# A four-layer graph network: first-layer normalisation inside the edge loop, one outer product on ScalarE, message reads of 256 rows

### Which function is being tuned?

```python
# layer 0 (2 and 3 alike): weights of every edge from a small network, means at the target
h = silu(edge_scalars @ (Wfc1 / sqrt(FC_IN)));  w = h @ (Wfc2 / sqrt(FC_H))
f0, f1 = x0 @ Wl1_0 * a * inv8, einsum('num,uv->nvm', x1, Wl1_1) * a[..., None] * inv32
e0, e1 = f0[edge_src], f1[edge_src]
...
return sc + alpha * conv
# layer 1: messages summed at node `row`, then products of node features and sums
msg = concatenate([m0, m1.reshape(e, 96)], axis=-1)
agg = segment_sum(msg, row, num_segments=n);  a0, a1 = agg[:, :64], agg[:, 64:].reshape(n, 32, 3)
u0 = einsum('nu,nv,uvw->nw', xs, a0, Wu_ss) * INV64 + einsum('nui,nvi,uvw->nw', xv, a1, Wu_vv) * (...)
u1 = einsum('nu,nvi,uvw->nwi', xs, a1, Wu_sv) * ... + einsum('nui,nv,uvw->nwi', xv, a0, Wu_vs) * ...
...
x = _layernorm(x + layer(x))        # after each of the four layers
```

### Which lines change?

Three things change. Layer 0 joins `HEADS`, so its layernorm and the rows of layer 1's table are made within the edge loop for 20 blocks, and the publish stage that follows handles 5 blocks in place of 25. Piece 0 of the outer products moves from VectorE to ScalarE, which makes 64 activations of 64 columns for each block in place of 48. The messages are read in transfers of 256 rows (two rows in each partition) with four semaphores of each kind in place of 512 rows with two; compares and groups of matmuls are of 256 rows too, and the 16 tiles of buffer are the same. Some semaphores are merged or moved, with no other effect.

```diff
+HB = BT // 2
-HEADS = (2,)
+HEADS = (0, 2)
...
-        hot = attr2[:, :, :].rearrange("p a (j n) -> p a j n", j=BT)
+        hot = attr2[:, :, :].rearrange("p a (x j n) -> p (a x) j n", x=2, j=HB)
+        rows4 = gathered[:, :, :, :].rearrange("p h (x j) c -> p (h x) j c", x=2)
...
@@ sync engine, the reads
-                            for a in range(2):
-                                row = nc.s_assert_within(start + (i * READ + a * (BT * P)), 0, T * P + BT * P,
+                            for a in range(4):
+                                row = nc.s_assert_within(start + (i * READ + a * (HB * P)), 0, T * P + 3 * HB * P,
...
                                 sp.wait_ge(q["mm_done"][a], g + 1)
                                 sp.sem_inc(go, 1)
                                 sp.wait_ge(q["rows_in"][a], g * 16 + 16)
                                 sp.sem_inc(go, 1)
-                                sp.dma_start(gathered[:, ds(g % 2 * 2 + a, 1), :, :].rearrange("p o j c -> p (o j c)"),
-                                             msgs[ds(row, BT * P), :].rearrange("(p j) c -> p (j c)", p=P))\
+                                sp.dma_start(rows4[:, ds(g % 2 * 4 + a, 1), :, :].rearrange("p o j c -> p (o j c)"),
+                                             msgs[ds(row, HB * P), :].rearrange("(p j) c -> p (j c)", p=P))\
                                     .then_inc(q["rows_in"][a], 16)
@@ GpSimd, ahead of its outer products
                         pool.wait_ge(z["read"], b + 2)
                         held()
+                        pool.wait_ge(z["ax"], b + 2)
+                        held()
@@ ScalarE, outer
-                        for p in (1, 2, 3):
+                        for p in range(4):
                             for u in range(16):
@@ TensorE, read
-                            for a in range(2):
+                            for a in range(4):
                                 pe.wait_ge(q1["hot_ready"][a], g + 1)
-                                for j in range(BT):
+                                for j in range(HB):
                                     last = mm(banks[0][:, 256:256 + D], hot[:, a, j, :],
-                                              gathered[:, ds(g % 2 * 2 + a, 1), j, 0:D].rearrange("p o c -> p (o c)"),
+                                              rows4[:, ds(g % 2 * 4 + a, 1), j, 0:D].rearrange("p o c -> p (o c)"),
                                               start=False, stop=False)
@@ VectorE, read and outer
+                    dve.wait_ge(z["ax"], b + 1)
                     v.tensor_scalar(node_id[:, :], iota[:, :], blk128[:, ds(b, 1)], None, ALU.add).then_inc(z["nid"], 1)
...
-                        for a in range(2):
+                        for a in range(4):
...
-                                            .broadcast_to([P, BT, P]),
+                                            .broadcast_to([P, HB, P]),
...
-                def outer(b):
-                    dve.wait_ge(z["ax"], b + 2)
-                    for p in range(1):
-
-                        dve.wait_ge(z["zT_ps"], b * NG + 2 * p + 2)
-                        v.tensor_tensor(zs[:, p, :].rearrange("p (u v) -> p u v", v=S),
-                                        cols(x_all, b, 16 * p, 16).unsqueeze(2).broadcast_to([P, 16, S]),
-                                        cols(conv_all, b, 0, S).unsqueeze(1).broadcast_to([P, 16, S]), ALU.mult)\
-                            .then_inc(z["z_s"], 1)
```

More of the change, by code:

```diff
@@ L318, in gnn_kernel @@
             for n, k in (("got", BT),) + (tuple((n, 2) for n in (
-                    "nodes_in", "hit_ready", "coef_ready", "fold_done", "fold_ready", "step_done",
-                    "rows_in", "hot_ready", "mm_done")) if l == 1 else (("s2_ready", 2), ("node_done", 2))):
+                    "nodes_in", "hit_ready", "coef_ready", "fold_done", "fold_ready", "step_done")) +
+                                      (("rows_in", 4), ("hot_ready", 4), ("mm_done", 4)) if l == 1 else (("s2_ready", 2), ("node_done", 2))):
                 sems[l][n] = [sem(f"{n}{j}_{l}") for j in range(k)]
@@ L325, in gnn_kernel @@
         lsem = {n: sem("l_" + n) for n in ("xs", "xT_ps", "xT", "own_ps", "own", "out_ps", "row", "stored",
-                                           "ang_in", "ang_out", "var_in", "var_out")}
+                                           "var_in", "var_out")}
         ln_own = sem("ln_own")
         psem["stored"] = [sem(f"p_stored{k}") for k in range(U)]
-        bsem = {n: sem("b_" + n) for n in ("nid", "agg_ps", "ax", "acc", "out", "axT_ps", "axT", "y_ps", "y_used", "z_s", "z_a", "z_v", "read", "zT_ps", "zT",
+        bsem = {n: sem("b_" + n) for n in ("nid", "agg_ps", "ax", "acc", "out", "axT_ps", "axT", "y_ps", "y_used", "z_a", "z_v", "read", "zT_ps", "zT",
                                            "z_mm", "done")}
-        ssem = {n: sem("s_" + n) for n in ("zero", "filled", "cnt", "off_ps", "set_in", "set_ps")}
+        ssem = {n: sem("s_" + n) for n in ("zero", "filled", "set_in", "set_ps")}
         final = sem("final")
@@ L837, in sine @@
                     def sine(c):
-                        act.wait_ge(lsem["ang_in"], c + 1)
+                        act.wait_ge(nsem["func_in"], c + 3)
                         nc.scalar.activation(small[:, 8:10, ds(c, 1)], small[:, 6:8, ds(c, 1)], ACT.Sin)\
-                            .then_inc(lsem["ang_out"], 1)
+                            .then_inc(nsem["func_out"], 1)
                     vb = headed(l)
@@ L910, in _ @@
                 if l == 2:
-                    act.wait_ge(r["func_in"], l + 1)
+                    act.wait_ge(r["func_in"], l + 1 + EARLY)
                     nc.scalar.activation(small[:, 8:10, EARLY:NB], small[:, 6:8, EARLY:NB], ACT.Sin).then_inc(r["func_out"], 1)
@@ L963, in _ @@
                     barrier(act, "act")
-                act.wait_ge(r["func_in"], l + 1 + (l >= 2))
+                act.wait_ge(r["func_in"], l + 1 + (1 + EARLY) * (l >= 2))
                 lo = NB - 3 if l == 3 else EARLY if l in HEADS else 0
@@ L1214, in _ @@
                 if l == 0:
-                    pe.wait_ge(ssem["cnt"], 1)
+                    pe.wait_ge(ssem["set_in"], 7)
                     mm(banks[6][:, 0:NB], lower[:, :], cnt[:, :], start=True, stop=True)
-                    mm(banks[6][:, NB:2 * NB], ones[:, :], cnt[:, :], start=True, stop=True).then_inc(ssem["off_ps"], 1)
+                    mm(banks[6][:, NB:2 * NB], ones[:, :], cnt[:, :], start=True, stop=True).then_inc(ssem["set_ps"], 1)
                 if l == 1:
@@ L1229, in transposed @@
                             if q % 2 == 0:
[L1230 to L1233, removed]
+                                pe.wait_ge(z["z_a"], b * 4 + q // 2 + 1)
                         else:
@@ L1518, in read @@
                             v.tensor_tensor(hot[:, a, :, :],
-                                            gathered[:, ds(g % 2 * 2 + a, 1), :, D:MW].rearrange("p o j c -> p (o j) c")
-                                            .broadcast_to([P, BT, P]),
-                                            node_id[:, :].unsqueeze(1).broadcast_to([P, BT, P]), ALU.is_equal)\
+                                            rows4[:, ds(g % 2 * 4 + a, 1), :, D:MW].rearrange("p o j c -> p (o j) c")
+                                            .broadcast_to([P, HB, P]),
+                                            node_id[:, :].unsqueeze(1).broadcast_to([P, HB, P]), ALU.is_equal)\
                                 .then_inc(q1["hot_ready"][a], 1)
-                def outer(b):
-                    dve.wait_ge(z["ax"], b + 2)
-                    for p in range(1):
-                        dve.wait_ge(z["zT_ps"], b * NG + 2 * p + 2)
-                        v.tensor_tensor(zs[:, p, :].rearrange("p (u v) -> p u v", v=S),
-                                        cols(x_all, b, 16 * p, 16).unsqueeze(2).broadcast_to([P, 16, S]),
-                                        cols(conv_all, b, 0, S).unsqueeze(1).broadcast_to([P, 16, S]), ALU.mult)\
-                            .then_inc(z["z_s"], 1)
                 def update(b):
@@ L1567, in bilinear @@
                 with dve.Fori(1, NB) as b:
-                    outer(b - 1)
                     read(b)
@@ L1571, in bilinear @@
                     update(b - 1)
-                outer(NB - 1)
                 dve.sem_inc(z["read"], 1)
@@ L1704, in angle @@
                         step(v.tensor_scalar(col(6), col(2), 3.1415925, -3.1415925, ALU.min, ALU.max))
-                        v.tensor_scalar(col(7), col(6), 0.5, None, ALU.mult).then_inc(lsem["ang_in"], 1)
+                        v.tensor_scalar(col(7), col(6), 0.5, None, ALU.mult).then_inc(nsem["func_in"], 1)
                     def gated(c):
@@ L1711, in gated @@
                         step = steps(upd_own, c * 5 + NB * 5)
-                        dve.wait_ge(lsem["ang_out"], c + 1)
+                        dve.wait_ge(nsem["func_out"], c + 3)
```

(8 more changed lines are left out.)

### Where does the old version spend its time?

One profiled execution on the slowest core, in us unless ns is written; L12 is line 12 of the kernel. 1 busy time (PEld: TensorE's weight loads), 2 busy tenths in 40 slices (PEclk: granted clock), 3 DMA queues, 4 the chain that ended last, 5 costly groups with the idle time before them and its releaser, 6 DMA issues.

```text
span 5372.8 us, 113845 instructions
## 1 busy us (share of the span) xinstructions
PE 4207.8 (78%) x22938; PEld 2549.7 (47%) x22939; DVE 2846.2 (53%) x8004; ACT 2025.4 (38%) x6652; POOL 3390.2 (63%) x3399
## 2 busy tenths in 40 slices
PE   3888888878666666658888877888888878888888
PEld 2444444444455555546666653334344344444554
DVE  5465666653333333336666664555555545555554
ACT  1333333333222222235555552344444433444443
POOL 0777777752777777732233334777777657777776
PEclk8889888988877777789999987898888889999999
DMA  2222222222222222233333312222222222232222
GB/s 75 71 71 71 71 72 71 71 64 98 79 80 79 79 79 79 79 103 94 97 96 96 94 49 56 69 71 71 71 71 71 66 55 71 72 73 72 72 73 69
DMA packets 317442, 406.13 MB, mean 76 GB/s; under 512 B 124984, under 2 KB 228136, under 8 KB 317240
## 3 DMA queue, kind: packets, MB, share of 16 engines
q0 software_dynamic: 156288, 267.35, 18.9%
q1 hardware_dynamic: 155542, 135.00, 9.2%
q10 hardware_dynamic: 5538, 3.00, 0.3%
HBM read 319.26 MB, written 85.77 MB: 75 GB/s over the span
## 4 chain that ended last, share of the span: by engine, by line
POOL 18%; issue 15%; PE 8%; DMA 7%; DVE 3%; DVEq 2%; SPq 1%; ACT 1%; POOLq 1%; ACTq 0%
POOL gathered L641 14%; DMA gathered<-msgs 4%; DMA idx_slot<-in_src_t 3%; POOL aggT L679 2%; POOL aggT L672 2%; PE ps L1253 1%; PE ps L1084 1%; PE ps L1066 1%; PE ps L1284 1%; PE ps L1241 1%; PE ps L1077 1%; PE ps L1028 1%; PE ps L1058 0%; DVEq L339 0%; DVEq L343 0%
## 5 line engine op out<-in xcount | busy, mean ns | idle before, releaser
L641 POOL DMA_INDIRECT gathered<-table,idx_slot x2448 | 2338.5, 955 | 1011.9 <-issue 990.2
L886 ACT ACTIVATE ebuf<-ps,mask_k 128x96 f32<-128x96 f32 (+1 forms) x3030 | 752.8, 340 | 988.7 <-PE ps L1077 969.4
L623 POOL DMA_INDIRECT msgs<-gathered,idx_slot x808 | 788.2, 976 | 362.8 <-issue 177.7
L1084 PE MATMUL ps<-ebuf 128*128 128x448 f32 (+1 forms) x1512 | 816.5, 624 | 212.4 <-DVE ebuf L1759 99.1
L1783 DVE TENSOR_TENSOR ebuf<-ps,gathered 128x256 f32<-128x256 f32 x606 | 257.1, 424 | 1027.9 <-POOLq L639 922.4
L1066 PE MATMUL ps<-w,hidT 64*128 64x192 f32 (+1 forms) x4872 | 724.4, 361 | 5.6 <-ACT hidT L758 5.0
L1066 PEld LDWEIGHTS ps<-w,hidT 64*128 64x128 f32 (+1 forms) x4872 | 539.7, 197 | 348.0 <-issue 262.8
L1788 DVE TENSOR_TENSOR ebuf<-ps,gathered 128x384 f32<-128x384 f32 x1212 | 613.7, 548 | 0.0
L1077 PE MATMUL ps<-ebuf 128*32 128x320 f32 x4848 | 460.2, 452 | 181.0 <-DVE ebuf L1793 180.5
L1058 PE MATMUL ps<-attr,w 128*128 128x256 f32 (+1 forms) x1224 | 520.8, 509 | 37.6 <-DMA attr<-in_a8T 15.6
L672 POOL TENSOR_TENSOR aggT<-x_all,conv_all 128x1024 f32 x75 | 142.1, 1923 | 588.5 <-DVEq L1570 579.5
(11 more groups left out here) (341 smaller groups left out, 5415.0 us busy)
## 6 DMA issues: line engine op xcount, KB each, us to landing
gathered<-msgs SPq DMA_DIRECT2D x244, 322.0 KB, 3.1
gathered<-table,idx_slot POOLq DMA_INDIRECT x2448
ebuf<-table SPq DMA_DIRECT2D x202, 75.0 KB
msgs<-gathered,idx_slot POOLq DMA_INDIRECT x808, 2.4
table<-ebuf SPq DMA_DIRECT2D x25, 400.0 KB, 2.3
attr<-in_a16T SPq DMA_DIRECT2D x408, 16.0 KB
attr<-in_a8T SPq DMA_DIRECT2D x408, 8.0 KB
table<-row_out SPq DMA_DIRECT2D x75, 80.0 KB, 1.6
```

Of the source, the lines that this page charges most:

```text
L623: pool.indirect_dma_start(msgs[:, :], bass.IndirectOffsetOnAxis(ap=idx_slot[:, s0:s0 + 1], axis=0), gathered[:, h, j, :], None).then_inc(q ...
L641: pool.indirect_dma_start(gathered[:, h, j, 0:D], None, table[l][:, :], bass.IndirectOffsetOnAxis(ap=idx_slot[:, h * BT + j:h * BT + j + 1 ...
L886: last = nc.scalar.activation(stage[:, a, c1:c1 + V * m].rearrange("p (m c) -> p m c", c=V), win_chunks[:, c0:c0 + step * (m - 1) + 1:step ...
L1084: mm(ps_node[:, 0:wagg], s2[:, a, :], stage[:, a, 0:wagg], start=False, stop=False)\
```

### How fast was the old version?

| | before |
|---|---|
| median of 3 runs, us | 5363.39 (5355.65 to 5367.04) |
| profiled execution: its own time, us | 5376.01 |
| profiled execution: span, us | 5372.8 |
| granted TensorE clock, mean | 0.884 |
| busy share of PE / DVE / ACT / POOL | 78% / 53% / 38% / 63% |
| line 641, gathers: count, busy us | 2448, 2338.5 |
| line 1253, read matmuls: count, busy us, mean ns | 1952, 328.3, 317 |
| line 558, message reads: count, KB, median us to landing | 244, 322.0, 3.1 |

### What was predicted before the run?

Prediction: GpSimd's gathers pace layer 0's edge loop; in the bilinear stage TensorE's read waits on VectorE's chain, with ScalarE as cap. 5363 - 33 (layer 0 and publish) - 65 (bilinear) = 5265 us, range 5215 to 5320 us.

### What happened to the run time?

New time over old: 0.9942, so faster.

The changed kernel takes 5333.68 us (median of 6 runs, 5331.85 to 5338.92) against 5367.76 us before (median of 6, 5355.65 to 5371.09): a ratio of 0.9942, 95% interval 0.9929 to 0.9955. That is 34 us, about a third of the 98 us forecast, and above the forecast range of 5215 to 5320 us.

What follows compares the result with a forecast made beforehand.

Steps and rivals of the forecast that it cites:

- 33 us from layer 0's layernorm within the edge loop: Layer 0 and publish: 68 us saved in publish less 35 us charged to the edge loop leaves 33 us gain.
- 65 us from the bilinear stage: Bilinear stage: reads begin about 2.5 us earlier, last piece ends sooner; 2.7 us for each of 24 blocks, 65 us.
- Publish shorter by 68 us: Publish stage after layer 0: about 100 us for 25 blocks; 20 blocks moved out at 3.4 us give 68 us.
- 35 us paid back in the edge loop: Layer 0's edge loop: TensorE over 90% busy and ScalarE's function switches cost 1.7 us for each of 20 blocks, 35 us.
- VectorE's outer product off the path: Bilinear stage: without its 1.23 us, and with the first compare half as long, read matmuls start about 1.8 us earlier.
- A shorter last piece: End of a block's read in the bilinear stage: the last piece takes less time from landing to end; within the 2.7 us.
- ScalarE as the cap: Bilinear stage: 64 activations take about 15.4 us against 10.83 us for 45, just inside the shortened read.

Runs made afterwards that it cites:

- first change alone: The kernel before with only `HEADS = (0, 2)` and its merged semaphores, outer products and reads as before: 5329.89 us, ratio 0.9913.

### Why was the prediction wrong?

The forecast was 98 us in two terms: 33 us from layer 0's layernorm within the edge loop, 65 us from the bilinear stage. The measured gain was 34 us. The first change alone gained 43 us, more than the 33 forecast for it; the bilinear stage gained nothing and became 10 us longer.

**Main cause of the gain.** With the first change alone the kernel took 5329.89 us against 5373.22 us before, ratio 0.9913, no worse than with all three changes (0.9942). With all three the time from layer 0's last gather to layer 1's first scatter fell from 116.6 to 44.0 us, and the edge loop grew by 24.6 us.

**Publish shorter by 68 us: right.** 20 blocks at 3.4 us each were forecast; from its first normalised block to the first scatter it took 100.3 us before and 32.4 us after. What GpSimd starts at 1294 us is layer 1's first scatter and not a gather, as the prediction has it; the length of the stage does not change by that.

**35 us paid back in the edge loop: right in kind, too high.** It was 24.6 us, and 30.3 us with the first change alone. TensorE was to rise over 90% busy from 83%, with 5 us more in a block; it rose to 87%, 33 us for all the early blocks together. Some 11 us of it are twenty stalls of GpSimd of 0.3 to 1.8 us each over the usual 0.30 us, and 12.6 us are one gap at the end, where the store of the last early block stands in the sync engine's program ahead of the last index transfer. The sync engine waited 17.9 us for ScalarE at this store. That the store's place causes the gap is read from this wait and the order of the issues in the trace; no run tested it. Layer 2 of the kernel before has the like of it, 11.33 us at 4293 us. ScalarE's switches between functions were there as forecast, two per block:

```profile
L839 ACT ACT_TABLE_LOAD x20 | 25.7, 1283 | 0.3
L879 ACT ACT_TABLE_LOAD x20 | 25.7, 1283 | 0.3
```

These two groups of the changed kernel's layer 0 add 51.4 us to ScalarE (times 20, mean 1283 ns), and it had that time to spare. The Trainium skill, page "ScalarE: Activation LUTs", section "What ACT_TABLE_LOAD costs", gives about 1283 ns for a load; the trace agrees.

**65 us from the bilinear stage: this is the step that failed.** The forecast was that the reads begin about 2.5 us earlier and that a block gains 2.7 us. A block with a full read, which is all but the last two, took 34.23 us before and 34.18 us after, a gain of 0.05 us. Two parts of the step were wrong. The first transfer that the read sets off was issued 6.9 us after the block's update before and 5.5 us after, in the mean: 1.4 us earlier and not 2.5. And from that issue to GpSimd's start it then took 13.6 us and not 12.4, which ate the rest. The prediction took for granted that transfers of half the size would carry rows at the old rate. They did not. Before, two transfers of 512 rows were in flight, landing in 3.1 us, and 1024 rows took 3.6 us. In transfers of 256 rows the sync engine's own instructions set the pace, 0.88 us from one issue to the next and 1.25 us at the turn of its loop, 3.88 us for 1024 rows. The mean distance of all blocks, the short last ones with them, went from 33.16 to 33.31 us, not to 30.5. That the issue is the limit is shown by two runs: with two increments of a semaphore fewer for each transfer this distance fell to 32.23 us and the time to 5310 us, with four more it rose to 35.89 us and the time to 5403 us. With half of the messages not read, so that each transfer carried half of the bytes, it was 32.90 us. A smaller part, 0.2 us of a block, is GpSimd's own: it starts 0.75 us after VectorE's last compare begins and not 0.56 us, and in between stands the wait for one more semaphore that the change put there.

The Trainium skill, page "Perfetto Trace Analysis", section "What 'DMA-bound' means", names the sequencer that issues the transfers as one of the things a kernel bound by DMA can be bound on. The two runs and the chain of waits agree. By that section such a sequencer's track is solid with DMA instructions, and here the measurement differs: the DMA instruction takes 0.34 us of every 0.88 us, and the rest is other instructions of the loop. The same page, section "DMA Optimizations", says that splitting transfers may let a task end sooner where the DMA engines are mostly idle. Here their busy share in the stage was 0.33, and splitting alone cost 0.12 us per block.

The larger transfers would not have saved the forecast either. With the reads back at 512 rows and the other changes kept a full block took 34.06 us, and with 512-row transfers but compares and matmuls of 256 rows 34.13 us: there the landings, two in flight at 3.1 to 3.6 us, held the pace. So the cost of the split as such is small (0.12 us per block); what failed is the gain, because the reads were paced by transfers before and after. Transfers of 512 rows with more than two in flight were not tried.

**VectorE's outer product off the path, 1.23 us per block: mis-sized.** The prediction had the read matmuls start 1.8 us earlier by this and by the shorter first compare (1.23 us and half of 0.69 us are 1.6 us). From the block's update to the first read matmul it was 4.7 us before and 4.15 us after in the mean of the full blocks: 0.56 us earlier. The sync engine's first transfer came another 0.8 us earlier, since the first group has four matmuls in place of eight. The part up to the node numbers went from 2.87 to 2.57 us, 0.3 us, since 1.7 us of other work, mostly two register loads on VectorE, had run beneath the outer product and now stand bare. What the move is worth is seen with the reads at 512 rows: a full block took 34.06 us with it and 34.22 us without, 0.16 us less.

**A shorter last piece: right, but off the path.** TensorE began the products 0.55 us after GpSimd's start and not 1.55 us after it, and then waited 1.20 us for GpSimd's outer product where it had waited 0.22 us. GpSimd starts when VectorE has finished the read; a faster TensorE does not bring it forward.

**ScalarE as the cap: right for a full read, and missed at the end.** 15.4 us were forecast for 64 activations and 15.38 us measured, inside the read. But the last two blocks' activations have a short read or none beside them, and there each set of 64 delays the products by what it is longer than 48 (15.37 against 11.56 us). From GpSimd's start in the last block but one to the last update it was 45.1 us before and 53.8 us after; with the reads put back to 512 rows 52.8 us, and with the first change alone 45.3 us. The prediction put nothing down for this. It is 8.7 of the 10 us that the stage became longer, and more than the move gained in all full blocks (3.4 us). The rest of the loss at the end, 2.8 us, lies in publish for layer 2 and stays open.

### What carries over to other kernels?

Before splitting a transfer, read what lies between two issues in the chain of waits: if a landing stands there, smaller transfers with more in flight look free, but the issuing engine's instructions per transfer (here 0.88 us with 256 rows) become the next limit, so work out rows per microsecond under both. Where that engine is the limit, every helper instruction in its loop costs its own time times the transfers on the path: leaving out two increments for each transfer made this stage 26 us shorter, where the split and the moved outer product together had made it 10 us longer. An instruction taken off an engine is worth only what does not reappear beneath it: look for register loads and waits that it covered. And look at the last turns of a loop by themselves: work that hides behind a transfer in every full block is bare where the transfers run out, and a mean over all blocks mixes the two.

### What did the runs show of the hardware?

- A semaphore increment that is an instruction of its own on the sync engine cost 0.06 us in front of a transfer (four took 0.24 us). Four of them for each transfer made the bilinear stage 62 us longer. Leaving out two that rode on waits saved 0.11 us for each transfer.
- A transfer of 161 KB landed in 2.3 us, of 322 KB in 3.1 us and of 80.5 KB in 1.9 us: a quarter of the bytes saves little over a third of the time.
- The stage boundaries are far steadier than the total. Over the profiles of this study layer 0's first gather came between 128.7 and 140.9 us, a spread of 12 us ahead of any changed code, while the mean distance of the blocks in the bilinear stage was 33.16 and 33.15 us in the two kernels that are alike there. Effects of a few us are read from the stage, not from the total.
